# Layer 1 attention: row maxima over 64 rows in pairs of query tiles, values summed in one bank, x added by VectorE

## The edit

The next chunk's maxima are made from the high part of the queries alone, 64 rows of contraction; two matmuls, one in each half of the array's rows, fill two of four banks, and VectorE reduces both banks with one instruction. The low parts of the values are summed into the same 65 columns as the high parts, so each query tile and key tile has three matmuls instead of two, all four query tiles fit one bank, and VectorE divides from there. VectorE adds x while it scales the output from PSUM; ScalarE then adds the offset and writes the result, and GpSimd's residual addition is gone. Turning y moves from key tile 7 to 6. The core of the diff:

```diff
-    MX = 3
+    PAIRS = PARTS // 2
+    GROUP = 1
+    MX = 4
...
+    OW = CI + 1
...
-    LIFT = 12 * math.log(2.0)
+    LIFT = 6 * math.log(2.0)
...
-        o_ps = ctx.enter_context(nc.psum_tensor("o_ps", [P, 2, 512], F32))
+        o_ps = ctx.enter_context(nc.psum_tensor("o_ps", [P, 512], F32))
...
+        def pairs_of(kt):
+
+            groups = PAIRS // GROUP
+            first, last = (-(-min(slot, PART_SLOTS) * groups // PART_SLOTS) for slot in (kt, kt + 1))
+            return range(first * GROUP, last * GROUP)
...
-            def residual(b, g, i, u):
-                pool.wait_ge(z_ready, g + 2)
-                pool.wait_ge(stored[u], (b * GROUPS + i // UNROLL + 1) * 16)
-                pool.tensor_tensor(res[:, u, :], z_sb[:, u, :],
-                                   x_sb[:, bass.ds(b % 2, 1), bass.ds(i * QC, QC)]
-                                   .rearrange("p a n -> p (a n)"), ALU.add).then_inc(res_ready, 1)
...
-            def max_scores(u, part, use, at, keys):
-
-                pe.wait_ge(mx_reduced, use + (1 - MX))
-                key = (part % SUBS) * SUB
+            def max_scores(u, pair, use, keys):
+
+                pe.wait_ge(mx_reduced, use + (2 - MX))
+                key = (pair % SUBS) * SUB
                 width = min(SUB, KEYS - key)
-                pe.matmul(mx_ps[:, at % MX, 0:width], q_hl[:, u, (part // SUBS) * P:(part // SUBS + 1) * P],
-                          keys[:, key:key + width], start=True, stop=True).then_inc(mx_done, 1)
+                for n, (half, some) in enumerate(q_halves):
+                    q = some.start + pair // SUBS * P
+                    mm = pe.matmul(mx_ps[:, use % MX + n, 0:width], q_hl[half, u, q:q + P],
+                                   keys[half, key:key + width], start=True, stop=True)
+                mm.then_inc(mx_done, 2)
...
-                    o = o_ps[:, q // 2, (q % 2) * VW:(q % 2 + 1) * VW]
-                    pairs = [(o, prob_high(kt), v_t[:, kt, :]),
-                             (o[:, 0:LO], probs_low[:, kt % RING_P, :], v_t[:, kt, 0:LO])]
+                    o = o_ps[:, q * OW:(q + 1) * OW]
+                    terms = [(o, prob_high(kt), v_t[:, kt, 0:LO]),
+                             (o[:, 0:CI], prob_high(kt), v_t[:, kt, LO:VW]),
+                             (o, probs_low[:, kt % RING_P, :], v_t[:, kt, 0:LO])]
...
-                            pe.wait_ge(o_copied, g * 2)
+                            pe.wait_ge(y_ready, g)
...
-                    if kt == 7 and not first:
+                    if kt == 6 and not first:
                         turn_y(g - 1)
...
             def take_z(u, g):
-                act.wait_ge(z_done, g + 1)
-                act.wait_ge(res_ready, g + 1)
-                act.activation(z_sb[:, u, :], m_ps[:, :], ACT.Identity, bias=OFFSET, scale=INV).then_inc(z_ready, 1)
+                act.wait_ge(z_ready, g + 2)
+                act.wait_ge(stored[u], (g // UNROLL + 1) * 16)
+                act.activation(res[:, u, :], z_sb[:, u, :], ACT.Identity, bias=OFFSET).then_inc(res_ready, 1)
...
+            def reduce_max(pair, use):
+                tile, sub = divmod(pair, SUBS)
+                dve.wait_ge(mx_done, use + 2)
+                dve.tensor_reduce(part_max[:, :].rearrange("p (half q s) -> p half q s", half=2, s=SUBS)[:, :, tile, sub],
+                                  mx_ps[:, use % MX:use % MX + 2, 0:min(SUB, KEYS - sub * SUB)],
+                                  AX.X, ALU.max).then_inc(mx_reduced, 2)
...
-                dve.tensor_copy(o_sb[:, :, :].rearrange("p (bank q) c -> p bank q c", q=2),
-                                o[:, :, :, LO:VW]).then_inc(o_low, 1)
-                dve.reciprocal(o_rec[:, :].rearrange("p (bank q) -> p bank q", q=2),
-                               o[:, :, :, CI]).then_inc(o_copied, 1)
-                dve.wait_ge(o_low, g + 1)
-                dve.tensor_tensor(o_sb[:, :, :].rearrange("p (bank q) c -> p bank q c", q=2),
-                                  o_sb[:, :, :].rearrange("p (bank q) c -> p bank q c", q=2),
-                                  o[:, :, :, 0:CI], ALU.add).then_inc(o_copied, 1)
-                dve.wait_ge(o_copied, (g + 1) * 2)
-                dve.tensor_tensor(y_sb[:, :, :], o_sb[:, :, :],
+                o = o_ps[:, 0:QT * OW].rearrange("p (q v) -> p q v", v=OW)
+                dve.reciprocal(o_rec[:, :], o[:, :, CI]).then_inc(o_turned, 1)
+                dve.wait_ge(o_turned, g + 1)
+                dve.tensor_tensor(y_sb[:, :, :], o[:, :, 0:CI],
                                   o_rec[:, :].rearrange("p (q a) -> p q a", a=1).broadcast_to([P, QT, CI]),
                                   ALU.mult).then_inc(y_ready, 1)
+
+            def add_x(b, i, u, g):
+                dve.wait_ge(z_done, g + 1)
+                dve.wait_ge(res_ready, g + 1)
+                dve.scalar_tensor_tensor(z_sb[:, u, :], m_ps[:, :], INV, x_sb[:, b % 2, i * QC:(i + 1) * QC],
+                                         ALU.mult, ALU.add).then_inc(z_ready, 1)
...
-                    if kt == 8 and not first:
+                    if kt == 7 and not first:
                         low_y(g - 1)
+                    if kt == 9 and not first:
+                        add_x(b, i - 1, (u + UNROLL - 1) % UNROLL, g - 1)
```

More of the change, by code:

```diff
@@ L935, in layer1 @@
         probs_low = sb("probs_low", [P, RING_P, QC], F16)
-        o_sb = sb("o_sb", [P, QT, CI])
         o_rec = sb("o_rec", [P, QT])
@@ L977, in layer1 @@
         pv_done = sem("pv_done")
-        o_low = sem("o_low")
-        o_copied = sem("o_copied")
+        o_turned = sem("o_turned")
         y_ready = sem("y_ready")
@@ L1005, in prob_high, with uses_before @@
             return probs[:, kt % RING_P, :].bitcast(BF16).rearrange("p (n half) -> p n half", half=2)[:, :, 1]
-        def parts_of(kt):
-            return range(min(kt, PART_SLOTS) * PARTS // PART_SLOTS, min(kt + 1, PART_SLOTS) * PARTS // PART_SLOTS)
+        def pairs_of(kt):
+            groups = PAIRS // GROUP
+            first, last = (-(-min(slot, PART_SLOTS) * groups // PART_SLOTS) for slot in (kt, kt + 1))
+            return range(first * GROUP, last * GROUP)
         def at_edge(i):
             return i < UNROLL or i >= CHUNKS - UNROLL
[L1014 to L1023, removed]
+        def uses_before(b, i):
+            conv = min(max(i - UNROLL, 0), CHUNKS - 2 * UNROLL) * len(KV_SLOTS)
+            return b * FRAME_USES + START_USES + i * PARTS + conv
         def chunk_loop(eng, chunk):
@@ L1030, in chunk_loop @@
                 for i in range(CHUNKS):
-                    chunk_group[0] = i // UNROLL
                     chunk(b, b * CHUNKS + i, i, i % UNROLL, i == 0, i if i >= CHUNKS - UNROLL else False)
@@ L1085, in _ @@
                 pool.sem_inc(stored[u], 16)
-            def residual(b, g, i, u):
-                pool.wait_ge(z_ready, g + 2)
-                pool.wait_ge(stored[u], (b * GROUPS + i // UNROLL + 1) * 16)
-                pool.tensor_tensor(res[:, u, :], z_sb[:, u, :],
-                                   x_sb[:, bass.ds(b % 2, 1), bass.ds(i * QC, QC)]
-                                   .rearrange("p a n -> p (a n)"), ALU.add).then_inc(res_ready, 1)
             def chunk(b, g, i, u, first, last):
-                before = (u + UNROLL - 1) % UNROLL
                 for kt in range(KT):
@@ L1099, in chunk @@
                                        ALU.subtract).then_inc(low_done, 1)
[L1100 to L1110, removed]
+            chunk.start, chunk.end = lambda: None, lambda b: None
             chunk_loop(pool, chunk)
@@ L1128, in conv_q, with conv_kv @@
                 mm.then_inc(q_done, 1)
-            def max_scores(u, part, use, at, keys):
-                pe.wait_ge(mx_reduced, use + (1 - MX))
-                key = (part % SUBS) * SUB
+            def max_scores(u, pair, use, keys):
+                pe.wait_ge(mx_reduced, use + (2 - MX))
+                key = (pair % SUBS) * SUB
                 width = min(SUB, KEYS - key)
-                pe.matmul(mx_ps[:, at % MX, 0:width], q_hl[:, u, (part // SUBS) * P:(part // SUBS + 1) * P],
-                          keys[:, key:key + width], start=True, stop=True).then_inc(mx_done, 1)
-            def conv_kv(slot, column, use, at):
-                if use is not None:
+                for n, (half, some) in enumerate(q_halves):
[3 more added lines that the diff above has]
+                mm.then_inc(mx_done, 2)
+            def conv_kv(slot, column, use, free=True):
+                if free:
                     pe.wait_ge(mx_reduced, use + (1 - MX))
-                pe.matmul(mx_ps[:, at % MX, 0:CONV], w_kv[:, :],
+                pe.matmul(mx_ps[:, use % MX, 0:CONV], w_kv[:, :],
                           x_sb[:, bass.ds(slot, 1), bass.ds(column, CONV)].rearrange("p a n -> p (a n)"),
@@ L1169, in values @@
                 for q in range(QT):
-                    o = o_ps[:, q // 2, (q % 2) * VW:(q % 2 + 1) * VW]
```

(76 more changed lines are left out.)

## The computation

```
q = theta(x)                 # 64 x 9216 per frame
k = maxpool2(phi(x))         # 64 x 2304
v = maxpool2(g(x))           # 2304 x 64
attn = softmax(q^T k)        # 9216 x 2304
y = attn @ v                 # 9216 x 64
out = (W y + b) * inv + (beta - mean * inv) + x      # inv = gamma / sqrt(var + eps)
```

## Where the time went without the edit

| | |
|---|---|
| median time | 5416.92 us |
| profiled execution: its own time, its span | 5409.54 us, 5407.8 us |
| granted TensorE clock, mean share of full speed | 0.985 |
| TensorE matmul busy | 5047.5 us (93%) |
| VectorE busy | 4302.8 us (80%) |
| GpSimd busy | 3730.5 us (69%) |
| ScalarE busy | 3358.3 us (62%) |
| VectorE maxima, L1432 | 2900 x 632 ns |
| GpSimd low halves, L1098 | 2592 x 1062 ns |

### Its profile

How to read it: one execution, slowest core, us unless ns; L and a number is a source line. 1 busy time by engine, 2 the same in 40 slices (tenths; PEclk the granted TensorE clock), 3 DMA queues, 4 the chain that set the end, 5 groups by cost and what they waited for, 6 DMA issues and landing times.

```text
span 5407.8 us, 173211 instructions
## 1 busy us (share of the span) xinstructions
PE 5047.5 (93%) x70922; PEld 3623.0 (67%) x71490; DVE 4302.8 (80%) x9781; ACT 3358.3 (62%) x6660; POOL 3730.5 (69%) x3994
## 2 busy tenths in 40 slices
PE   4999999999999969999999999999999999999998
PEld 3776767777777746666666666666666666666666
DVE  2888888888888867887887877787787787778787
ACT  0666666666666645666666566666666656666656
POOL 1444444444444437888888888888888888888888
PEclk8999999999999989999999999999999999999999
DMA  6666666666666620001001001001001001000000
GB/s 128 132 131 129 131 126 131 128 130 133 130 134 131 130 97 9 13 13 46 13 13 48 13 11 48 13 13 47 12 13 48 13 13 46 13 13 13 13 11 15
DMA packets 620336, 330.63 MB, mean 61 GB/s; under 512 B 583995, under 2 KB 585449, under 8 KB 615273
## 3 DMA queue, kind: packets, MB, share of 16 engines
q1 hardware_dynamic: 619561, 319.60, 26.4%
HBM read 211.25 MB, written 108.28 MB: 59 GB/s over the span
## 4 chain that ended last, share of the span: by engine, by line
PE 46%; DVE 15%; issue 1%; POOL 1%; ACT 0%; DMA 0%; SPq 0%; POOLq 0%; ACTq 0%
PE o_ps L1174 12%; PE st_ps L1163 11%; PE mx_ps L1135 9%; PE st_ps L1161 6%; DVE part_max L1432 6%; PE mx_ps L1142 3%; DVE y_hl L1466 3%; DVE y_sb L1458 2%; PE m_ps L1125 2%; PE m_ps L1188 1%; PE m_ps L1157 1%; DVE o_sb L1454 1%; DVE q_hl L1425 1%; DVE o_sb L1449 1%; DVE q_mx L1427 1%
## 5 line engine op out<-in xcount | busy, mean ns | idle before, releaser
L1098 POOL TENSOR_TENSOR probs_low<-probs 128x512 f16<-128x512 f32 x2592 | 2695.3, 1062 | 525.4 <-ACT probs L1327 481.1
L1432 DVE TENSOR_REDUCE part_max<-mx_ps 128x1 f32<-128x512 f32 (+1 forms) x2900 | 1723.4, 632 | 476.7 <-PE mx_ps L1135 471.2
L1327 ACT ACTIVATE probs<-st_ps 128x512 f32<-128x512 f32 x2592 | 1533.5, 597 | 839.1 <-PE st_ps L1163 794.0
L1163 PE MATMUL st_ps<-q_hl,k_hi 128*128 128x512 f32 x2592 | 1514.6, 584 | 1.5 <-DVE q_mx L1442 1.5
L1174 PE MATMUL o_ps<-v_t,probs 128*128 128x129 f16 x10368 | 1330.0, 223 | 16.9 <-POOL probs_low L1098 16.9
L1174 PEld LDWEIGHTS o_ps<-v_t,probs 128*128 128x128 bf16 x10368 | 930.4, 98 | 534.5 <-issue 304.8
L1174 PE MATMUL o_ps<-v_t,probs_low 128*128 128x65 f16 x10368 | 1027.8, 193 | 0.0
L836 POOL TENSOR_TENSOR probs_low<-probs 128x336 f16<-128x336 f32 x576 | 431.2, 749 | 800.6 <-ACT probs L668 800.6
L1135 PE MATMUL mx_ps<-k_hi,q_hl 128*128 128x512 f32 (+1 forms) x2720 | 877.5, 380 | 42.1 <-DVE part_max L1432 42.1
L1174 PEld LDWEIGHTS o_ps<-v_t,probs_low 128*128 128x128 f16 x10368 | 860.7, 99 | 43.2 <-issue 43.2
L1161 PE MATMUL st_ps<-q_mx,k_lo 128*128 128x512 bf16 x2024 | 774.4, 383 | 3.2 <-DVE q_mx L1442 3.2
(11 more groups left out here) (166 smaller groups left out, 8284.1 us busy)
## 6 DMA issues: line engine op xcount, KB each, us to landing
g_far<-layer_g SPq DMA_DIRECT2D x96, 720.0 KB, 6.1
g_near<-layer_g SPq DMA_DIRECT2D x96, 432.0 KB, 4.8
x_rows<-in_x_dram SPq DMA_DIRECT2D x96, 384.0 KB, 5.6
layer_out<-z_row SPq DMA_DIRECT2D x96, 384.0 KB, 6.6
x_sb<-layer_out SPq DMA_DIRECT2D x32, 1152.0 KB, 9.3
out_dram<-res SPq DMA_DIRECT2D x144, 256.0 KB, 2.0
layer_g<-g_parts SPq DMA_DIRECT2D x96, 288.0 KB, 3.2
gr_win<-rgb_fields_padded SPq DMA_DIRECT2D x480, 33.5 KB
```

Source lines behind the costliest of these rows:

```text
L1098: pool.tensor_tensor(probs_low[:, kt % RING_P, :], probs[:, kt % RING_P, :], prob_high(kt), ALU.subtract).then_inc(low_done, 1)
L1163: pe.matmul(st_ps[:, kt % 2, :], k_hi[:, kt * P:(kt + 1) * P], q_hl[:, u, :], start=False, stop=True).then_inc(st_done, 1)
L1327: act.activation(probs[:, kt % RING_P, :], st_ps[:, kt % 2, :], ACT.Exp).then_inc(exp_done, 1)
L1432: dve.tensor_reduce(part_max[:, part:part + 1], mx_ps[:, at % MX, 0:min(SUB, KEYS - part % SUBS * SUB)], AX.X, ALU.max).then_inc(mx_reduce ...
```

## On the chip

The edit cost 1.0% of the run time.

The changed kernel takes 5476.81 us (median of 4 runs, 5466.11 to 5479.01) against 5419.05 us (median of 4 runs) of the kernel before beside it: ratio 1.0101, 95% interval 1.0077 to 1.0125. It is 58 us slower, where 437 us less was forecast from the median of before. The granted clock is not the cause: at the same mean of 0.985, one execution of the changed kernel took 5466.11 us and one of the kernel before 5409.54 us.

What follows compares the result with a forecast made beforehand. TensorE and VectorE were to fall below GpSimd, whose 18.9 us a chunk plus about 1.2 us of remaining waits make 20.1 us: 3.0 us less, times 144 chunks 432 us, so 4,980 us, range 4,880 to 5,130.

Steps and rivals of the forecast that it cites:

- that TensorE was held by VectorE: In each layer 1 chunk, TensorE waits for VectorE to empty the maxima's banks; lighter VectorE work helps cut 3.0 us.
- that the two halves would save 1 to 2 us a chunk on TensorE: Next chunk's maxima on TensorE: half-height matmuls overlapping only in part save 1 to 2 us of 4.6 us.
- the ten pairs of before: Maxima on TensorE before the change: two take 0.46 us one after the other, ten such pairs 4.6 us.
- GpSimd as the new floor: GpSimd loses the 1.27 us residual addition per chunk; its remaining 18.9 us become the floor, above TensorE and VectorE.
- the third value matmul is nearly free against the wide one: Value matmuls on TensorE: a 129 column one becomes two of 65 columns, each giving way after 0.03 us, load included.
- The case named as the strongest way to a slower kernel: Third value matmul's weight load not hidden, 0.1 us each, 7.2 us a chunk: near 5,850 us; slower by over 0.5%: 0.05.

## Review

### Why the forecast was wrong

**The main cause: each change between full-height and half-height matmuls holds TensorE up, and the pair gains less than that.** Take the median time from the start of a key tile's last score to that of its first value matmul, and what maxima between them add to the 425 ns that it takes without any. These times fit together in one sum. A pass of 512 columns takes 232 ns (two at full height add 463 ns). Two half-height matmuls side by side add 524 ns; in the same half, one after the other, 751 ns; two overlapping pairs in a row 758 ns, so that the second pair adds one pass of 234 ns. So the overlap is real and worth 227 ns or more a pair, and what remains, 524 - 234 = 290 ns, is the way into the 64-row shape and back, whatever is done inside. With 256 columns it is the same: half a pass is 117 ns, and 408 - 117 = 291 ns. Here each pair pays it alone. A chunk has eight pairs of 512 columns, which lose 61 ns each, and two of 256 columns, which lose 173 ns: 0.83 us a chunk, 120 us over 144 chunks. Not all of that can be won back, since once in a chunk, behind a pair of 256 columns, TensorE waits for VectorE's y_sb at either height: by the mean instead of the median times, which count the waits, it is 0.58 us a chunk, 84 us. Putting the same pairs back to full height, with everything else as changed, took the kernel from 58 us over the kernel before to 15 us under the one that ran beside it (5393.02 against 5408.21 us), 73 us; this alone turns a small gain into the loss. The Trainium skill, page "TensorEngine Tiling (Array Packing)", section "Key Properties" under "Tiling Modes", has it that "Changing tiling mode (not just tile) drains the TensorE"; the trace agrees with it, in that the pair's weight load comes after a pause of 0.35 us and only with its matmul, where with full-height maxima the load ran 0.23 us ahead of its matmul.

**Failed step: that TensorE was held by VectorE, so that lighter work on VectorE would bring 3 us a chunk.** The forecast took the VectorE pieces in the chain of waits of before for idle time of TensorE. In one chunk that chain stays on VectorE from 3512.51 to 3516.20 us. TensorE of the kernel before in that very stretch, in order of time:

```profile
3512.54 0.23 PE L1174 MATMUL o_ps<-v_t,probs 128*128 128x129 f16 x1
...
3513.63 0.58 PE L1163 MATMUL st_ps<-q_hl,k_hi 128*128 128x512 f32 x1
3514.05 0.62 PE L1135 MATMUL mx_ps<-k_hi,q_hl 128*128 128x512 f32 x2
...
3515.26 0.58 PE L1163 MATMUL st_ps<-q_hl,k_hi 128*128 128x512 f32 x1
3516.20 0.38 PE L1135 MATMUL mx_ps<-k_hi,q_hl 128*128 128x256 f32 x1 [0.36 <-DVE part_max L1432]
```

TensorE worked through nearly all of it. From the last score to the next maximum it took 0.94 us where 0.42 us is usual, so the stall was 0.52 us of those 3.7. The waits of TensorE's matmuls for VectorE in the kernel before, 2100 to 5200 us, which are 133 chunks (who waited, for what: us in total, times, longest; y_hl is the turned y in two halves, part_max the maxima of the parts, neg_max those of a query):

```profile
PE m_ps L1188 <- DVE y_hl L1466: 49.2, 133, 2.1
PE mx_ps L1135 <- DVE part_max L1432: 39.4, 105, 0.4
PE m_ps L1157 <- DVE neg_max L1437: 14.2, 36, 0.4
```

They are 102.8 us, 0.8 us a chunk. The profile counts only 0.36 of the 0.52 us above as idle; if each of the 274 waits is 0.16 us longer in the same way, it is about 1.1 us a chunk, an estimate. The forecast wanted 3.0. A chain names what released the last step; it doesn't say that the other engines were idle beside it. TensorE's own work nearly filled the 23.1 us, and a lighter VectorE could give back only the small rest: with full-height pairs, the lighter VectorE and GpSimd and the third value matmul together, the kernel is 0.3% faster than before (ratio 0.9968), not 8%. The changed kernel's terms add up the same way: 0.6 to 0.8 us more for the maxima and 0.3 us more for the values make 0.9 to 1.1 us, and the chunk grew by 0.4 us (58 us over 144), so that 0.5 to 0.7 us came back, an estimate.

**Failed step: that the two halves would save 1 to 2 us a chunk on TensorE.** The overlap came, about 2 us a chunk: with both matmuls of each pair in the same half, where they run one after the other, the kernel took 306 us more over 144 chunks. But the changes of shape took ten times 0.29 us, 2.9 us, so that the saving became a loss of 0.8 us. The forecast allowed for a partial overlap and put the change of shape at nothing. It also put the ten pairs of before at 4.6 us, as if all had 512 columns; with two of 256 they are 4.2 us by the starts.

**Failed step: GpSimd as the new floor, 18.9 us a chunk.** GpSimd did lose the 1.27 us of its residual addition, and its 18 subtractions still take 1.04 us each. But it stood idle 5.5 us in a chunk of 23.6 us, waiting for exponentials of scores that TensorE had not made. It was not the bound before (4.2 us idle in a chunk) nor after.

**Right: the third value matmul is nearly free against the wide one.** Eight value matmuls (four of 129 columns) took 365 ns a key tile, twelve of 64 or 65 columns take 382 ns: 17 ns, 0.3 us a chunk. The case named as the strongest way to a slower kernel, 0.1 us for the weight load of each third matmul, did not come: leaving the third matmul out saves 125 ns a key tile for four of them, 31 ns each. The kernel did get slower, which the forecast gave a chance of 5%, but not for the reason that it named. The run without the third matmul also shows what binds: 2.25 us less TensorE work a chunk made the kernel 204 us faster, though VectorE, ScalarE and GpSimd had as much to do as with it (4086.8, 3328.2 and 3531.7 us busy against 4094.1, 3334.5 and 3534.9).

**What stays open.** By the starts about 0.09 us of the 290 ns lie ahead of a pair's first matmul (0.51 us from the score, against 0.42 us for a full-height one) and about 0.2 us behind it; why they lie so, and why two overlapping pairs in a row save more by the starts than in the time, was not settled. With two pairs in every second slot, of half or of full height, TensorE's wait of 1.0 to 1.2 us a chunk for the low half of y came on top; an order that avoids both was not tried.

### What to carry to other kernels

Before a chain of waits is read as stalls, look at the bottleneck engine's own records in the same stretch: only a start that comes later than its usual distance is idle time. Matmuls of another height in the array pay for the way there and back, here 290 ns, so they have to come in groups whose overlap exceeds it: one pair of 512 columns gains some 230 ns by its overlap and loses, two in a row win on TensorE (758 ns against 933 ns at full height). And whoever groups them must look at what the other engines then have in front of their urgent work.

### What the runs showed of the hardware

- Two 64-row matmuls of 512 columns in different row halves run side by side: one merged line of 0.50 us for both, against 0.73 us in the same half. The Trainium skill, page "TensorEngine Tiling (Array Packing)", section "Theoretical Speedup", speaks of up to 2x for a dimension of 64 or less; the two stand at 234 against 463 ns here once the change of shape is taken off, and at 524 ns with it.
- The full-height float32 load of the maxima runs under the matmul ahead of it (0.23 us before its own matmul), while the first load of half height after full-height work begins only with its matmul, after a pause of 0.35 us. The load of the values begins only with its matmul too, behind maxima of either height (pauses of 0.24 and 0.26 us).
- Value matmuls of 64 or 65 columns follow one another every 30 ns (median; mean 32 ns), each with a weight load of 128x128.
- VectorE's reduction of two banks at once, 1024 elements, takes 1224 ns; two reductions of one bank were 632 ns each on average, some of them of 256 elements. Its product of 128x256 went from 1.0 us on average (1.11 us in the chunk shown), with both operands in SBUF, to 0.42 us with one of them in PSUM.
